# Unread identity matmuls on TensorE around the stage ends of an eight-layer kernel

### What does this kernel compute?

```python
x = x + tanh(g_xattn[0]) * L0_xattn(layernorm(x), ctx, ...)   # gated memory over (1, 256), 8 heads
x = x + tanh(g_ffn[0])   * L0_ffn(layernorm(x), ...)          # ternary weights, silu * up, two gelu layers
x = x + tanh(g_xattn[1]) * L1_xattn(layernorm(x), ctx, ...)   # 16 heads, softmax
x = x + tanh(g_ffn[1])   * L1_ffn(layernorm(x), ...)          # quantised; scales from the maximum of the whole tensor
x = x + tanh(g_xattn[2]) * L2_xattn(ctx, ctx, layernorm(x))   # 16 heads, masked
x = x + tanh(g_ffn[2])   * L2_ffn(layernorm(x), ...)          # 8 experts, router
x = x + tanh(g_xattn[3]) * L3_xattn(layernorm(x), ctx, ctx)   # one head of 128
x = x + tanh(g_ffn[3])   * L3_ffn(layernorm(x), ...)          # 2 x (local attention, window 64; gated gelu)
```

### Which lines change?

A helper, `keep_busy`, issues a number of matmuls of the bf16 identity against itself, repeated over 512 columns, into a PSUM bank that nobody reads before it is written again. It is called at 16 places on TensorE, 18 times in all, for 240 matmuls: at the start or end of stages, and in a few places within one. Where a fixed moment is wanted, a wait stands ahead of it. `ident_bf` is now made on ScalarE earlier in `gates`, with a semaphore of its own.

```diff
--- before.py
+++ after.py
@@ -179,6 +179,12 @@
 def spread_heads(ap, w):
 
     return ap[:, :, None].broadcast_to([ap.shape[0], ap.shape[1], w])
+
+
+def keep_busy(pe, m, bank, count):
+
+    for _ in range(count):
+        pe.matmul(bank, m.ident_bf[:], repeat_heads(m.ident_bf[:], TPC), start=True, stop=True)
 
 
 def repeat_heads(ap, h):
@@ -212,7 +218,7 @@
         names = ("consts weights ones_set joined head_made bias_spread bias_made rows_made lines_made center_set powers_set"
                  " measured halved squared_x spread_made rooted powered normed_x turned copied averaged centered gated fb_made"
                  " absed exped logged ls_made cum_made a_made top_made low_made low_turned floored scaled half_lined"
-                 " k_rounded q_lined q_rounded")
+                 " k_rounded q_lined q_rounded bf_made")
         e = {n: st.sem(n) for n in names.split()}
         x_in = [st.sem(f"x_in{c}") for c in range(NCH)]
         ctx_in = [st.sem(f"ctx_in{s}") for s in range(SUPERS)]
@@ -451,8 +457,9 @@
                     s, part = divmod(n - LAG, 4)
                     if n >= LAG and part == 3:
                         floor(s)
+                    if n == NCH - 1:
+                        act.copy(m.ident_bf[:], m.ident[:]).then_inc(e["bf_made"], 1)
                 act.wait_ge(e["ones_set"], 16 * len(later_consts))
-                act.copy(m.ident_bf[:], m.ident[:])
                 act.copy(m.causal_bf[:], m.causal[:])
 
             @block.tensor
@@ -502,7 +509,12 @@
                         gates(s)
                     s, part = divmod(n - LAG, 4)
                     if n >= LAG and part == 3:
+                        if s == SUPERS - 1:
+                            pe.wait_ge(e["bf_made"], 1)
+                            pe.wait_ge(e["centered"], NCH)
+                            keep_busy(pe, m, centered_v, 22)
                         turn_low(s)
+                keep_busy(pe, m, centered_v, 5)
 
 
     with Stage(nc, "memory") as st:
@@ -759,6 +771,7 @@
                                              start=True, stop=True)
                     last.then_inc(mixed, 1)
 
+                keep_busy(pe, m, out_bank[1], 14)
                 pe.wait_ge(ready, 2)
 
                 def step(u):
@@ -768,6 +781,8 @@
                         when((u + 3) // 2, lines, NT // 2)
 
                 each_step(step)
+                pe.wait_ge(exped, NT)
+                keep_busy(pe, m, z[0], 34)
 
 
 def normed_chunk(dve, m, dst, first):
@@ -956,6 +971,9 @@
                         last.then_inc(up[j], 1)
 
                 def middle(it, j, n, w, src, ready):
+                    if it == j == n == 0:
+                        pe.wait_ge(hidden[0], past(F))
+                        keep_busy(pe, m, banks[0][0], 10)
                     pe.wait_ge(ready[j], past(it * F + F))
                     if it == 0:
                         pe.wait_ge(h_lo, n + 1)
@@ -985,6 +1003,7 @@
                         last = pe.transpose(y_banks[j][:, t * P:t * P + P], y[j][:, t * P:t * P + P], m.ident[:])
                     last.then_inc(y_turned[j], 1)
 
+                keep_busy(pe, m, banks[0][3], 18)
                 for j in range(2):
                     turn(0, j)
                 pe.wait_ge(w_lo, 2)
@@ -1207,6 +1226,7 @@
                                          start=True, stop=True)
                     last.then_inc(down[j], 1)
 
+                keep_busy(pe, m, m.B[1][:, CH:2 * CH], 10)
                 turn(0)
                 turn(1)
                 pe.wait_ge(late.router_in, 48)
@@ -1688,12 +1708,14 @@
                     pe.wait_ge(added, done(it, j, 1))
                     pe.matmul(y_out, oT[j % 2][:], wo[:], start=True, stop=True).then_inc(out_done, 1)
 
+                keep_busy(pe, m, m.A[0][:, 0:CH], 8)
                 pe.wait_ge(loaded, n_loaded)
                 last = pe.matmul(x_in, m.ones_row[:], bo[:], start=True, stop=not projected)
                 if projected:
                     pe.wait_ge(masked, 5)
                     last = pe.matmul(x_in, bv_wide[:], wo[:], start=False, stop=True)
                 last.then_inc(biased, 1)
+                keep_busy(pe, m, m.A[0][:, 0:CH], 9)
                 pe.wait_ge(masked, n_masked)
                 pe.wait_ge(ones_set, 8)
                 def step(it, j):
@@ -1711,6 +1733,8 @@
                         at4(it, j, -3, project_o, tiles)
 
                 steps4(step, tiles)
+                pe.wait_ge(shifted, done(tiles // 4 - 1, 3))
+                keep_busy(pe, m, m.A[0][:, 0:CH], 7)
 
 
 def l1_xattn(nc, m, d, own):
@@ -2072,6 +2096,8 @@
                     group_of(it, j, 3, -1, project_o)
 
                 steps4(step, NT)
+                pe.wait_ge(shifted, NT)
+                keep_busy(pe, m, m.A[0][:, 0:CH], 9)
 
 
 def l2_xattn(nc, m, d, own):
@@ -2208,6 +2234,7 @@
                                                  start=True, stop=True)
                     last.then_inc(mixed, 1)
 
+                keep_busy(pe, m, m.A[1][:, 0:CH], 6)
                 pe.wait_ge(late.l3x_in, 64)
                 pe.wait_ge(late.ctxT_in, 16)
                 for c in range(OWN_CH):
@@ -2594,6 +2621,7 @@
                     pe.matmul(everywhere[:, 0:kinds], ones2[0:kinds], diagonal[0:kinds, 0:kinds], start=True, stop=True)\
                       .then_inc(spread, 1)
 
+                keep_busy(pe, m, up01[:, 0:CH], 14)
                 pe.wait_ge(started, 1)
                 spread_highest(1)
                 pe.wait_ge(w_low, 1)
@@ -2651,6 +2679,9 @@
                         up(2, bank2[j][0], x)
                         gate(2, bank2[j][1], x).then_inc(last_made[j], 1)
                 spread_highest(1)
+                pe.wait_ge(up_kept, past(NCH))
+                pe.wait_ge(h_rounded, past(NCH - 5))
+                keep_busy(pe, m, up01[:, 0:CH], 32)
                 spread_highest(1)
 
                 for n in range(PIECES):
@@ -3056,6 +3087,7 @@
                                                      pT[j % 2][r, g, q], start=True, stop=True)
                     last.then_inc(mixed, 1)
 
+                keep_busy(pe, m, m.B[0][:, 0:CH], 26 if layer == 0 else 8)
                 pe.wait_ge(loaded, 16 * len(loads))
                 if layer == 0:
                     pe.wait_ge(zeroed, 1)
@@ -3265,6 +3297,7 @@
                                              start=(o == 0), stop=(o == F - 1))
                     last.then_inc(down[j], 1)
 
+                keep_busy(pe, m, m.A[0][:, 0:CH], 4)
                 pe.wait_ge(loaded, 16 * len(loads))
                 turn(0)
                 expand(0, range(F))

```

### What does the profiler show before the change?

One profiled execution on the slowest core, in us unless ns is written; L12 is line 12 of the kernel. 1 busy time (PEld: TensorE's weight loads), 2 busy tenths in 40 slices (PEclk: granted clock), 3 DMA queues, 4 the chain that ended last, 5 costly groups with the idle time before them and its releaser, 6 DMA issues. The chain is left out here.

```text
span 1645.0 us, 33732 instructions; the slowest of 8 cores (1633.4 to 1645.0 us)
## 1 busy us (share of the span) xinstructions
PE 1392.3 (85%) x13527; PEld 1035.2 (63%) x13527; DVE 920.3 (56%) x1813; ACT 904.3 (55%) x1580; POOL 698.0 (42%) x710
## 2 busy tenths in 40 slices
PE   5679977999999999997999999599961778487686
PEld 3456655887888888885667667487741555254363
DVE  6547674424033033022788888688798666484474
ACT  5635545555456456454877787422986432263352
POOL 5048867568465465463323333272000400182472
PEclk9979998999999999998999999799985788599798
DMA  6101120000000000000000000000202520000000
GB/s 183 47 28 35 35 73 30 1 1 0 0 1 1 1 1 1 1 1 13 22 15 15 22 15 10 2 1 1 115 20 96 139 66 1 14 2 18 10 9 20
DMA packets 33415, 43.67 MB, mean 27 GB/s; under 512 B 15550, under 2 KB 22380, under 8 KB 32492
## 3 DMA queue, kind: packets, MB, share of 16 engines
q1 hardware_dynamic: 32108, 41.41, 8.3%
q10 hardware_dynamic: 1152, 0.11, 0.1%
HBM read 34.18 MB, written 5.24 MB: 24 GB/s over the span
## 5 line engine op out<-in xcount | busy, mean ns | idle before, releaser
L1078 DVE TENSOR_TENSOR l0f_xs_lo<-A,l0f_xs_hi 128x512 fp32r<-128x512 f32 x16 | 11.0, 690 | 260.2 <-ACT l0f_xs_hi L1019 260.2
L1797 POOL TENSOR_TENSOR l1x_kx<-l1x_kT,l1x_head_of 128x512 f32<-128x512 f32 x64 | 66.6, 1040 | 182.8 <-PE A L1976 145.3
L894 POOL TENSOR_TENSOR l0f_hid_lo<-l0f_value,l0f_hid_hi 128x512 fp32r<-128x512 f32 x64 | 82.6, 1291 | 91.4 <-ACT l0f_hid_hi L1040 91.4
L883 POOL TENSOR_TENSOR l0f_hid_lo<-l0f_value,l0f_hid_hi 128x512 fp32r<-128x512 f32 x64 | 82.0, 1296 | 54.4 <-ACT l0f_hid_hi L1029 52.3
L888 POOL TENSOR_TENSOR l0f_mid_lo<-l0f_value,l0f_mid_hi 128x512 fp32r<-128x512 f32 x64 | 82.2, 1294 | 53.9 <-ACT l0f_mid_hi L1036 53.9
L1834 DVE TENSOR_REDUCE l1x_top<-A 128x16 f32<-128x1024 f32 x64 | 78.2, 1222 | 32.3 <-PE A L1976 32.3
L2044 PE MATMUL B<-l1x_vd,l1x_pT 128*64 128x54 f32 x2048 | 73.2, 224 | 10.8 <-ACT l1x_vd L1919 10.1
L1934 ACT ACTIVATE l1x_prob<-l1x_prob,l1x_scale 128x1024 f32<-128x1024 f32 x64 | 73.5, 1149 | 14.9 <-DVE l1x_prob L1839 13.1
L2044 PEld LDWEIGHTS B<-l1x_vd,l1x_pT 128*64 128x64 f32 x2048 | 65.7, 138 | 22.2 <-ACT l1x_vd L1919 13.5
L1839 DVE TENSOR_TENSOR l1x_prob<-A,l1x_top 128x1024 f32<-128x1024 f32 x64 | 78.4, 1225 | 2.2
L757 PE MATMUL B<-vd,memory_cT 64*64 64x68 f32 x2048 | 76.6, 225 | 0.0
(11 more groups left out here) (578 smaller groups left out, 4355.7 us busy)
## 6 DMA issues: line engine op xcount, KB each, us to landing
l1f_spill<-l1f_work SPq DMA_DIRECT2D x6, 768.0 KB, 3.3
X<-in_x SPq DMA_DIRECT2D x16, 256.0 KB, 10.4
gates_ctxT<-in_ctxT SPq DMA_DIRECT2D x4, 1024.0 KB, 6.0
memory_ctxT<-in_ctxT SPq DMA_DIRECT2D x16, 256.0 KB, 2.8
l1f_after_x<-l1f_spill SPq DMA_DIRECT2D x4, 768.0 KB, 5.8
early_h<-in_l0f_h SPq DMA_DIRECT2D x2, 1024.0 KB, 6.7
early_xctxT<-in_ctxT SPq DMA_DIRECT2D x8, 256.0 KB, 2.8
l1x_ctxT<-in_ctxT SPq DMA_DIRECT2D x8, 256.0 KB, 2.8
```

Source lines behind the costliest of these rows:

```text
L883: pool.tensor_tensor(hid[j][LO][:, o], value[j][:, o], plain(hid[j][HI][:, o]), ALU.subtract)\
L894: pool.tensor_tensor(hid[j][LO][:, o], value[j][:, o], plain(hid[j][HI][:, o]), ALU.subtract)\
L1797: pool.tensor_tensor(kx[t % 2][:], k[:, :, None, :].broadcast_to([P, 2, E, S]), head_of_4[:, None, :, None].broadcast_to([P, 2, E, S]), AL ...
```

### What were the times without the change?

| | |
|---|---|
| measured, median of 3 | 1651.39 us (1646.68 to 1767.43) |
| the profiled execution | 1646.77 us, span 1645.0 us (slowest core) |
| spans of the 8 cores | 1633.4 to 1645.0 us |
| granted TensorE clock, mean of each core | 0.919 to 0.931 |
| PE busy | 1392.3 us, 85% of the span, 13527 matmuls |
| DVE, ACT, POOL busy | 56%, 55%, 42% |

### Did it help?

About level: a run takes 0.2% less time than it did.

The change took 1644.55 us against 1648.67 us for the kernel before (medians of 20 runs each). The ratio is 0.998, with a 95% interval of 0.9971 to 0.9989: a gain of 0.2%, about 4 us, where 23 us were forecast. In some executions of either kernel the cores of one die show a lower clock and take some per cent longer, and the ratios leave those out. The granted clock did rise: by core it was 0.919 to 0.931 before and is 0.949 to 0.957 after.

A forecast was written before the change was run, and what follows sets the result against it. TensorE was taken as busy and at full clock in long stages, leaving only low-clock work behind gaps at stage ends. Gains of 34 us less a third, for VectorE and ScalarE steps and remaining gaps, gave 23 us: 1626 us, range 1607 to 1645.

The forecast's parts named there:

- the sum: All filled stage ends: gains of 34 us if TensorE set the pace everywhere, less a third, giving 23 us.
- first feed-forward: Start of the first feed-forward: a gain of 4 us from the higher clock.
- memory start: Start of the memory stage, after the end of the gates: a gain of 5 us from the higher clock.
- layer with rounding: Gated layer with rounding: a gain of 3 us from the higher clock.
- second attention: Second attention: a gain of 3 us from the higher clock.
- routed layer: Routed layer, with 2.14 us of transposes and 3.50 us of routing at low clock: a gain of 4 us.
- third attention: Third attention: a gain of 4 us from the higher clock.
- local attentions: The two local attentions: a gain of 7 us together from the higher clock.
- gated layers: The two gated layers: a gain of 4 us together from the higher clock.
- calls of 6, 8, 9 and 4 fills: Fills right behind a barrier: may delay real work by 1 to 2 us each.
- calls of 18 and 26: Fills in front of waits, off the path unless they overrun; the 26 take 7 to 10 us in an 11.71 us gap.
- the rival: At barriers, fills overrun and the clock still falls; some 13 of 18 calls cost 1 to 2 us: 1665 us, no separate chance.

### Why the forecast of 1626 us missed

The change fills TensorE's waits around stage ends with 240 unread matmuls (the fills), so that the real work behind them finds the high clock. The direction was right, and so was the first step: the granted clock rose from 0.93 to 0.95, and matmuls behind the gaps ran in up to half the time. The size was off by more than five times: 4 us (0.2%) instead of 23. The step that failed is the sum, 34 us of gains less a third, with nothing for the delay by the fills: they held up real work by 12.9 us, and the gains were 15.8 us. The measured 1644.55 us lies just inside the stated range of 1607 to 1645, which the sum behind it doesn't earn. (The forecast of 1626 is also 2 us below what its own 23 us give from the 1651.39 us of the page before.)

To separate the clock from all else, the change is compared with a kernel that issues the same 240 fills with one column each, whose clock stayed at 0.93 and which took as long as the kernel before within the interval (ratio 1.0005, 0.9977 to 1.0032). The table takes the start of the same instruction in both traces, median of the 8 cores, and splits the difference by place (us; one execution of each kernel). Cost is the delay that builds up with the fills, and gain is what comes back behind them; in the first feed-forward both are taken together as the loss that is left:

| place | forecast of the clock's gain | measured gain | cost of the fills | given back later |
|---|---|---|---|---|
| memory start | 5 | 2.7 | 0.3 | |
| first feed-forward | 4 | 0 | 3.3 | |
| layer with rounding | 3 | 0.2 | 0.3 | |
| second attention | 3 | 2.3 | 2.8 | |
| routed layer | 4 | 1.2 | | 1.7 |
| third attention | 4 | 1.8 | 2.1 | 0.4 |
| local attentions | 7 | 5.4 | 1.9 | 1.7 |
| gated layers | 4 | 2.2 | 2.2 | |
| sum | 34 | 15.8 | 12.9 | 3.8 |

**Main cause: the fills cost on the path nearly what the clock returned, 12.9 us of 15.8.** A barrier of all engines opens each stage. The forecast saw that the calls of 6, 8, 9 and 4 fills right behind one "may delay real work by 1 to 2 us each" and then left them out of the sum. It took the calls of 18 and 26 to be off the path, as it set them against the whole wait, 11.71 us in the first local attention. But the fills can only start behind the barrier, 4.8 us into that wait, and then the real work is 6.9 to 7.1 us away. In the other places it is nearer: 1.64 us in the first feed-forward, 0.16 in the third attention, 0.1 in the gated layers (all read from the kernel with one-column fills). TensorE has idled 1.3 to 5.1 us by then, so most such calls start at the low clock, cost up to twice as much and overrun. In the first feed-forward 18 fills took 6.00 us and put off the first transpose by 4.2 us, of which the faster transposes won back 1.1. In the second attention 8 and 9 fills moved the first transpose from 2.83 to 5.77 us behind the barrier. In the first local attention 26 fills took 7.5 to 8.7 us by core, and real work followed them at once. With these 83 late fills doubled the kernel was 15 us slower than the change (about 9 to 21 by the intervals), of 18 us of added work: the waits were used up. That the late fills are not all loss is shown by a kernel without them: its ratio to the kernel before was 0.9969 (0.9943 to 0.9995), where 12 us less than the change would have been 0.990. Taking them out removes the delay, and with it the higher clock, which was worth about as much.

**The second miss: the clock's gain was counted as if TensorE set the pace.** It came to 15.8 us of the 34, less than half; the forecast took off only a third. The first feed-forward shows it. With the fills TensorE's first 18 products were spaced by 0.23 us instead of 0.43 at first, so they took 2.4 us less, and it then waited 2.05 us for VectorE, whose chain through ScalarE was no faster. At the memory start the gain was 2.7 us and not 5, and there the forecast had read its rows on core 2 alone. The slice from 96 to 104 us stood at the low clock throughout only on that core; on the seven others it averaged 0.69 to 0.94 before the change. From the first pair of products of that stage to the sixth, core 2 gained 4.3 us (25.05 to 20.77), the median of the cores 2.5, and by core it was 1.4 to 5.7, one execution each. Two waits in that stretch, on ScalarE and VectorE (1.27 and 0.94 us), are as long as before. And even here the fills aren't free everywhere: on three of the eight cores those behind the barrier held up the first product by 1.5 to 1.8 us, which the median in the table hides.

The Trainium skill, in TensorE: Matmul & The Clock Gate, "Wait — 56ns, not 53.3ns?", has 426.7 ns from one matmul of 512 columns to the next on a cold array and 215.7 ns on a warm one. The traces agree: the first products behind the gap before the first feed-forward were 0.43 us apart, and 22 fills at full clock took 4.91 us where 8 took 1.89, which is 0.216 us for each of the 14 between.

**What was given back.** A faster start can make a gap further on, and the clock falls there. In the routed layer the change reached the wait for the routing weights 5 us earlier than the kernel before, but VectorE's chain was as long as ever. Windows of before and after, both core 0, with PE busy first and the granted clock after POOL:

```profile
1344.00:1352.00 8.00, 8.00 (x31) 4.49 (x30) 6.89 (x24) 2.76 (x5) 3.58 (x4) 0.88 0.00 0
1352.00:1360.00 8.00, 7.35 (x34) 4.53 (x33) 6.44 (x22) 1.19 (x2) 0.39 (x1) 1.00 0.01 2
```
```profile
1344.00:1352.00 8.00, 5.05 (x28) 3.57 (x27) 7.48 (x27) 0.60 (x1) 3.96 (x4) 0.89 0.00 0
1352.00:1360.00 8.00, 8.00 (x26) 4.90 (x25) 3.59 (x11) 1.20 (x2) 0.00 (x0) 0.68 0.00 0
```

With the change TensorE stood idle 2.95 of 8 us and the clock fell to 0.68 in the next slice; in the median of the cores the 1.2 us won there were gone by 1362 us. In the first local attention the same eight products took 1.97 to 1.98 us on three of eight cores after the change (0, 1, 3, 6 and 7 at 1.08), and 1.08 us on all cores before. Core 2 before and after:

```profile
1483.20 1.08 PE L3037 MATMUL A<-la_wv,la_hT 128*64 128x256 f32 x8
```
```profile
1474.91 1.98 PE L3068 MATMUL A<-la_wv,la_hT 128*64 128x256 f32 x8
```

What stays open: the table sums to 0.9 us lost. The two profiled executions end 0.5 us apart in favour of the change by the median of the cores (1635.2 against 1635.7 us), and 1.4 us the other way by the slowest core (1640.9 against 1639.5), while the runs say 4 us gained against the kernel before. Single executions differ by that much, and that of the one-column kernel was the fastest of 13. Which place carries the last 3 us was not resolved: the kernel with only the late fills had a ratio of 0.9979 (0.9949 to 1.0009) and the one with only those at the memory start 0.9993 (0.9957 to 1.0030).

What became of the rival: that the fills overrun and return nothing, 1665 us, did not come true, but half of it did. They overran, and the higher clock made up for it.

### What carries over to other kernels?

Fill a gap from its front, right behind the last real work and ahead of the barrier, not from behind the barrier: there the fills may start at the low clock and stand in line ahead of real work. (This is read from the traces: the 22 fills ahead of a wait ended 2 us before it did. No run moved the late fills to the front.) Before filling behind a barrier, measure how far the first real work is from the barrier, not how long the whole wait is. For each call, compare the end of the fills with the moment that the awaited input is complete; if real work follows the last fill with no idle time, the fills are on the path. Read the clock behind a gap on every core, since it recovered at different times on them. And count the clock's worth only over matmuls that nothing but TensorE holds up, and look for the next wait, where the time won turns into idle time again.

### What did the runs show of the hardware beyond that?

TensorE stood still in the middle of a run of small matmuls, waiting for nothing that the trace shows, while two loads of 1 MB ran. Before, PE on core 2:

```profile
226.72 0.43 PE L746 MATMUL A<-memory_qx,memory_ctxT 32*64 32x128 f32 x4
...
228.47 0.47 PE L746 MATMUL A<-memory_qx,memory_ctxT 32*64 32x128 f32 x12 [1.32 <-issue]
```

From one pair of cover products to the next this stretch took 4.8 to 9.0 us by core in the kernel before. In the change it took 4.2 us on seven cores and 7.0 on one, and in the kernels of the experiments 4.2 to 10.3. Between 218 and 240 us the change gained 4.3 us on the kernel before in this way (it was 1.6 us ahead, then 5.9, median of the cores), out of 5.1 by which the median spans of the two profiled executions differ. A reader who compares only these two profiles would credit it to the change.

The profile has a hint at the cause. The two traces show eleven idle times over 0.25 us of this kind between 217 and 234 us, seven before and four after. Each ends 1.3 to 1.6 us after the end of a 16 KB packet on queue q8, which the profile calls `instruction`. On core 4 before, the packet ran from 222.72 to 224.35 us, and TensorE went on at 225.96 after 3.21 us. So it may have waited for its own instructions, which the loads held up. No run tested it.
